# Reordering the mixing stage of a two-layer transformer kernel: down products, decay weights and deviations at other places of the queues

### What does this kernel compute?

```python
x = x + attention(layernorm(x))                      # L0
x = x + ffn(layernorm(x))                            # L0: down(silu(gate(x)) * up(x)), hidden 384
x = x + wkv_mixing(layernorm(x))                     # L1
x = x + moe(layernorm(x))                            # L1: 8 experts, top 2, capacity 320
...
# wkv_mixing: xs is x shifted by one token
K = (x*tmk + xs*(1-tmk)) @ Wk.T ; V = ... ; R = ...
# scan over time, per channel, with a running maximum p
p = max(pp, U + k); e1 = exp(pp - p); e2 = exp(U + k - p)
y = (e1*aa + e2*v) / (e1*bb + e2)
p2 = max(pp + w, k); aa = exp(pp + w - p2)*aa + exp(k - p2)*v ; bb = exp(pp + w - p2)*bb + exp(k - p2); pp = p2
output = (sigmoid(R) * y) @ Wo.T
```

### What does the change do?

Nothing is computed differently; work is moved within the lists of two engines, and one filler is added. On TensorE the down product and the output of chunk 2 and chunk 0 come before the three gates of chunk 3 (the second of which writes bank `xt` in place of `yw_bank`, so that `output(0)` no longer waits for all silus); the down product and output of the next round come before `subtract_max(2)` and `project_v(2)`; `transpose_w(2)` comes before the last `up`; `stay_busy(3)`, three products whose result nobody reads, comes before `project_v(3)`. On ScalarE `weigh(1, ...)` and `seeds(0)` come before the silus of chunk 3, and `seeds(1)` and `seeds(2)` come before `copy_m(1)` and `copy_m(2)`.

```diff
@@ TensorE, output(c)
                 if c:
                     pe.wait_ge(xw_added, c)
-                else:
-                    pe.wait_ge(ahead.silu_ready, HB * CHUNKS)
@@ TensorE, the list
             up(2, 2, u_bank)
-            gate(3, 0, g_bank)
             subtract_max(1)
-            gate(3, 1, yw_bank)
-            gate(3, 2, g_bank)
             ahead.down(pe, 2, yf_bank[:, :])
             output(0)
+            gate(3, 0, g_bank)
+            gate(3, 1, xt)
+            gate(3, 2, g_bank)
 
             project_r(1)
             up(3, 0, u_bank)
...
             up(3, 1, yf_bank)
+            transpose_w(2)
             up(3, 2, yw_bank)
-            transpose_w(2)
             project_k(2)
+            ahead.down(pe, 3, yf_bank[:, :])
+            subtract_max(2)
+            output(1)
             project_v(2)
-            subtract_max(2)
-            ahead.down(pe, 3, yf_bank[:, :])
-            output(1)
...
             count(0)
+            stay_busy(3)
             project_v(3)
@@ ScalarE, the list
             ahead.copy_f(act, 3, xt[:, :])
-            for k, bank_of in enumerate((g_bank, yw_bank, g_bank)):
+            weigh(1, 0)
+            weigh(1, 1)
+            seeds(0)
+            for k, bank_of in enumerate((g_bank, xt, g_bank)):
                 ahead.silu_of(act, 3, k, bank_of[:, :])
             nc.scalar.preload_act_table_set("natural_log_exp_and_others")
-            weigh(1, 0)
-            weigh(1, 1)
...
             copy_m(0)
-            seeds(0)
             ahead.normalize_w(act, 2)
...
+            seeds(1)
             copy_m(1)
-            seeds(1)
...
+            seeds(2)
             copy_m(2)
-            seeds(2)
```

### Where does the old version spend its time?

One profiled execution on the slowest core, in us unless ns is written; L12 is line 12 of the kernel. 1 busy time (PEld: TensorE's weight loads), 2 busy tenths in 40 slices (PEclk: granted clock), 3 DMA queues, 4 the chain that ended last, 5 costly groups with the idle time before them and its releaser, 6 DMA issues.

```text
span 423.5 us, 6830 instructions
## 1 busy us (share of the span) xinstructions
PE 354.2 (84%) x2403; PEld 215.5 (51%) x2403; DVE 282.0 (67%) x652; ACT 235.1 (56%) x418; POOL 176.9 (42%) x342
## 2 busy tenths in 40 slices
PE   6869998999999999999789899798848545899940
PEld 3334545474664746556465574363623232588830
DVE  4795576848848577585967476878887885244433
ACT  2858787748667594774454337786545521233310
POOL 3001818564362724688362203100029034777750
PEclk8889999999999999999999999898985685999985
DMA  8400000000000000000000005600010001355446
GB/s 232 114 2 0 2 0 2 2 2 0 2 2 0 2 2 2 1 2 2 0 2 0 2 0 128 242 2 0 2 56 0 2 29 35 85 152 155 122 134 200
DMA packets 18035, 18.18 MB, mean 43 GB/s; under 512 B 2937, under 2 KB 14234, under 8 KB 17746
## 3 DMA queue, kind: packets, MB, share of 16 engines
q1 hardware_dynamic: 14930, 12.95, 10.4%
q0 software_dynamic: 1440, 2.96, 2.6%
q10 hardware_dynamic: 1632, 1.84, 1.2%
HBM read 12.18 MB, written 5.67 MB: 42 GB/s over the span
## 4 chain that ended last, share of the span: by engine, by line
PE 59%; DVE 18%; ACT 8%; issue 5%; POOL 4%; DMA 4%; ACTq 0%; POOLq 0%; DVEq 0%
PE at_av L258 9%; PE at_sim L241 7%; PE at_misc L207 6%; PE at_misc L278 6%; PE mo_y L2023 5%; PE mo_h L2011 4%; PE at_misc L202 3%; DVE at_attn L613 3%; PE at_misc L222 3%; PE at_misc L271 2%; PE at_sim L1036 1%; PE mi_yf L1052 1%; PE at_sim L1052 1%; ACT at_attn L462 1%; DVE ah_lm_stats L1114 1%
## 5 line engine op out<-in xcount | busy, mean ns | idle before, releaser
L613 DVE TENSOR_TENSOR at_attn<-at_sim,at_attn 128x1024 f32<-128x1024 f32 x64 | 75.3, 1218 | 44.0 <-ACT at_attn L462 43.7
L462 ACT ACTIVATE at_attn<-at_sim 128x1024 f32<-128x1024 f32 x64 | 62.2, 1029 | 37.1 <-PE at_sim L241 36.8
L258 PE MATMUL at_av<-at_attn,at_v_raw 128*64 128x256 f32 x512 | 63.9, 393 | 0.5 <-DVE at_v_raw L604 0.4
L763 POOL TENSOR_TENSOR at_osq<-at_ob 128x512 f32<-128x512 f32 x32 | 35.0, 1100 | 62.0 <-ACT at_ob L470 61.4
L258 PEld LDWEIGHTS at_av<-at_attn,at_v_raw 128*64 128x64 f32 x512 | 34.6, 139 | 24.9 <-issue 8.0
L241 PE MATMUL at_sim<-at_q,at_k 32*128 32x256 f32 x512 | 39.9, 402 | 4.9 <-DVE at_attn L613 4.9
L2043 ACT ACTIVATE mo_hT<-mo_h,mo_b 128x320 f32<-128x320 f32 x32 | 16.6, 527 | 36.7 <-PE mo_h L2011 36.5
L207 PE MATMUL at_misc<-at_w_kv,at_xnT 128*128 128x512 f32 x64 | 34.6, 641 | 0.8 <-ACT at_sq_v L440 0.7
L241 PEld LDWEIGHTS at_sim<-at_q,at_k 32*128 32x128 f32 x512 | 24.6, 184 | 19.1 <-issue 9.3
L278 PE MATMUL at_misc<-at_w_out,at_ob 128*128 128x128 f32 x256 | 30.1, 276 | 0.0
L278 PEld LDWEIGHTS at_misc<-at_w_out,at_ob 128*128 128x128 f32 x256 | 29.3, 192 | 1.2 <-issue 1.2
(11 more groups left out here) (305 smaller groups left out, 678.8 us busy)
## 6 DMA issues: line engine op xcount, KB each, us to landing
mo_w<-in_L_ffn_w SPq DMA_DIRECT2D x16, 256.0 KB, 2.9
mo_answers<-mo_zero SPq DMA_DIRECT2D x2, 1024.0 KB, 9.4
mo_got<-mo_answers SPq DMA_DIRECT2D x6, 256.0 KB, 4.3
mo_rows<-ro_rows SPq DMA_DIRECT2D x4, 288.0 KB, 2.1
at_w_kv<-in_L_attn_Wkv ACTq DMA_DIRECT2D x1, 640.0 KB, 4.7
x_res<-in_L_attn_tokens SPq DMA_DIRECT2D x2, 256.0 KB, 6.4
at_w_out<-in_L_attn_Wout SPq DMA_DIRECT2D x1, 512.0 KB, 9.2
mo_b<-in_L_ffn_b SPq DMA_DIRECT2D x1, 512.0 KB, 4.8
```

Of the source, the lines that this page charges most:

```text
L258: last = mm(av[e * DV:(e + 1) * DV, half * T:(half + 1) * T], v_raw[b % 2][:, j, h * DV:(h + 1) * DV], attn[(2 * Q + half) % 4][:, e, j, : ...
L462: nc.scalar.activation(attn[n % 4][:, :, :, :].rearrange("p e j t -> p e (j t)"), sim[half][:, :, :], ACT.Relu).then_inc(relu_ready, 1)
L613: v.tensor_tensor(r, sim[half][:, :, :], r, ALU.mult).then_inc(attn_ready, 1)
L763: g.tensor_tensor(osq[b % 2][:, 2 * n:2 * n + 2, :], o, o, ALU.mult).then_inc(osq_ready, 1)
```

### How long did it take before?

| what | value |
|---|---|
| median of 3 runs (lowest to highest) | 423.25 us (422.43 to 424.39) |
| the profiled execution: time / span | 425.55 us / 423.5 us |
| mean granted TensorE clock | 0.924 of full |
| busy: TensorE products | 354.2 us, 84% of the span |
| busy: VectorE | 282.0 us, 67% |
| busy: ScalarE | 235.1 us, 56% |
| chain that ended last: TensorE / VectorE / ScalarE | 59% / 18% / 8% |

### What happened to the run time?

Change in run time: +0.44%.

The changed kernel takes 425.4 us (median of 32 runs, 421.23 to 428.48) where the kernel before takes 423.09 us (32 runs, 420.3 to 426.03). The ratio is 1.0044, with a 95% interval of 1.0025 to 1.0063: slower by about 1.9 us, a small but measured loss. The ratio is one of means and leaves out the three slow executions of after (428.23 to 428.48 us), so it comes to less than the 2.3 us between the medians.

What follows compares the result with a forecast made beforehand. No engine was taken as full in the mixing stage; a chain from TensorE to VectorE and ScalarE, once per chunk, sets the end. Sum: +0.3 - 0.8 - 1.2 = -1.7 us, so 421.6 us from 423.25, range 419.0 to 424.6.

Steps and rivals of the forecast that it cites:

- normalisation of chunk 2: Mixing stage: the normalisation of chunk 2, at 286.86 before, was put near 290.
- The residual add of chunk 2 comes 2.4 us earlier: FFN, chunk 2: with the down product moved ahead of two gates, the add can start near 278.1, 2.4 us earlier.
- TensorE stands idle for about 3.8 us before the third gate: TensorE, chunk 3: the third gate shares the first's bank, so idle roughly 3.8 us until the first silu is done.
- The residual add of chunk 3 comes between 0.6 us earlier and 1.7 us later, likeliest 0.3 later: FFN add of chunk 3: net of the first place, 0.6 us earlier to 1.7 later, entered in the sum as +0.3.
- strongest way to slower: Mixing stage: idle time drops the clock, receptance product at half pace, fill brings nothing, 425.5 us; slower given 0.13.
- Giving the down product of chunk 3 a place ahead of the maximum brings its add earlier: TensorE's second round: down product ahead of the maximum makes the next add earlier again; no separate size given.
- Three fill products before the value product of chunk 3 give back 0.8 us at the output product: TensorE, chunk 3: fill in 3.63 us of idle time; output product, about 1.0 us over full pace, gives 0.8 back.
- Seeds ahead of the copy bring the second scan of chunk 3 about 1.2 us earlier: VectorE's second scan, starting at 330.90 before: seeds ahead of the copy free it by about 1.2 us.

### Why was the prediction wrong?

The forecast was 421.6 us, 1.7 us faster; measured was 425.4 us against 423.09 us, a ratio of 1.0044 (1.0025 to 1.0063), slower.

**Main cause.** ScalarE now makes the seeds of chunk 0 before the silus of chunk 3, and the seeds wait for VectorE's adds. The third gate shares a PSUM bank with the first and so waits for the first silu: TensorE stands idle for 3.82 us, and behind that the gate and the receptance product run at a granted clock of 0.50, at twice their time (2.05, 1.91 and 1.89 us, where such a piece takes 1.02 us). The normalisation of chunk 2, behind all this, comes 5.29 us later than before. With four fill products in that idle time, and no wait moved, the stretch from the third gate to the first up fell from 5.26 to 2.65 us and the kernel took 421.84 us (0.9971 of before). With the third gate freed of the first silu by another bank it took 421.0 us (0.9963), and with the seeds of chunk 0 alone put back 422.26 us (0.9985). Each by itself brings the time back to that of before or below it. As the clock alone, with the wait kept, is enough for that, the half pace is enough to account for the loss; whether the wait costs anything beside it, these times do not show.

Point by point:

- *The residual add of chunk 2 comes 2.4 us earlier*, since the down product no longer stands behind two gates. Right: 2.45 us.
- *TensorE stands idle for about 3.8 us before the third gate.* Right: 3.82 us.
- *The residual add of chunk 3 comes between 0.6 us earlier and 1.7 us later, likeliest 0.3 later.* This is the step that failed: it came 2.09 us later, outside that range. The idle time was in the sum, the clock behind it was not: half pace was named only as the strongest way to slower. It cost 2.61 us between the third gate and the first up, and the normalisation of chunk 2 came 5.29 us later, at 292.15 us on before's time, where the forecast had about 290 us. That the add of chunk 3 was then only 2.09 us late was in part a piece of luck which the forecast did not have either: before, the key product of chunk 2 ran at half pace (1.88 and 1.92 us, behind 1.76 us of idle time), after, at full pace (1.10 and 1.02 us, behind 0.65 us), worth 1.59 us.
- *Giving the down product of chunk 3 a place ahead of the maximum brings its add earlier.* Right: with all of TensorE's second round back in its old order, the value product and the maximum ahead of that down product, the kernel took 428.17 us (1.0135 of before), and the add waited 1.42 us for the down product, where it does not wait in the changed kernel.
- *Three fill products before the value product of chunk 3 give back 0.8 us at the output product.* Wrong: the value product went from 2.04 to 1.10 us, but it does not stand in the chain that ended last, and the output product took 2.08 us, as before (2.07), behind 2.30 and 1.65 us of idle time that the fill does not reach. The term is 0.
- *Seeds ahead of the copy bring the second scan of chunk 3 about 1.2 us earlier.* Right: from the residual add of the mixing output of chunk 2 to that scan it is 4.45 us, where it was 5.82, so 1.37 us: VectorE no longer waits 1.26 us for the seeds. No run puts this move alone back; all five traces with it have 4.44 or 4.45 us.
- *Not foreseen:* 0.46 us more before the routing. The exponentials of the logits stand in ScalarE's list behind a copy that TensorE now delivers later, since the value product of chunk 2 was moved behind the output. This is read from the traces; no run tests it alone.

The sum as measured in the two traces is +2.09 + 0.46 + 0 - 1.37 = +1.2 us from the first key product on, where the forecast had +0.3 - 0.8 - 1.2. The forecast's own worst case, 425.5 us for half pace behind the idle time and a fill that brings nothing, was the mechanism that came, and nearly its time. That the time fits so well is in part chance, since that case had neither the 1.59 us of the key product nor the 0.46 us before the routing.

One thing lay in the trace of before all along. In this stage 1.76 us of idle time was followed by products of 1.88 and 1.92 us, 2.26 us by 1.92 and 1.81 us, and 3.63 us by 2.04 and 1.91 us; behind 1.51 us the pace stayed full (1.10 us). The forecast had read the last of these itself, to place the fill products, and did not carry it over to its own 3.8 us before the third gate: there, by these rows, half pace should have been the likeliest case. The Trainium skill has the mechanism on the page "TensorE: Matmul & The Clock Gate", in the section "HAM oscillation — how this bites in real kernels": an engine that waits long enough between bursts starts each burst at the low clock. This case's trace agrees: 0.50 granted behind 3.82 us of idle time.

### What carries over to other kernels?

When work is moved ahead on one engine, follow what now stands behind it: here seeds that depend on a third engine's adds moved ahead of silus that free a bank, and the wait went round to TensorE. Price idle time on TensorE twice, once for the wait and once for the half pace of what follows, and see whether a free bank or a few filler products right in the gap take it away; here four fill products right ahead of the third gate brought it back to full pace, and three others changed nothing at an output product that came behind 2.30 and 1.65 us more of idle time. And in a stage of many such moves, measure the moves one by one: in this change the new order of TensorE's second round gained 1.8 us at the add of chunk 3 and the seeds ahead of the copy 1.37 us at the scan, and one other move, of the seeds of chunk 0, was enough to make the whole slower.

### What did the runs show of the hardware?

The clock behind the same idle time is not the same from one trace to the next. At the value product of chunk 1, behind 2.26 us of idle time (2.25 in one trace), four of the six traces of this case have a product of 1.91 or 1.92 us and two have 1.02 us throughout. The trace of before:

```profile
269.47 0.63 PE L1021 MATMUL mi_xt<-ff_ident,ah_xf 128*128 128x128 f32 x4 [2.26 <-ACT ah_xf L1060]
...
270.85 1.92 PE L1336 MATMUL mi_v<-ah_xwT,wk_w_v 128*128 128x512 f32 x2
272.56 1.81 PE L1374 MATMUL mi_u<-ah_xfT,ff_w_gu 128*128 128x512 f32 x2
```

and that of the kernel with the seeds of chunk 0 put back:

```profile
269.96 0.63 PE L1021 MATMUL mi_xt<-ff_ident,ah_xf 128*128 128x128 f32 x4 [2.26 <-ACT ah_xf L1060]
...
271.28 1.02 PE L1336 MATMUL mi_v<-ah_xwT,wk_w_v 128*128 128x512 f32 x2
```

By the add of chunk 2 that is worth 1.6 us (22.05 and 22.06 against 23.64 to 23.75 us from the first key product, among kernels with the same order up to there). There is one trace of each kernel, so that this is chance from run to run is inferred from that equal order. So a difference of that size between single traces has to be looked for in the granted clock first, before it is put down to an edit. The page "TensorE: Matmul & The Clock Gate" of the Trainium skill has in its section "What's actually happening" that there are just two levels and that the moment of the change varies between runs; the rows agree, with pieces of 1.02 and of 1.9 us and few between.
